# First layer's rows through the messages' tile, reciprocals a beat earlier, and the last layer work seven beats later

**Profile.** The page is one execution under the profiler, slowest core; times in us unless marked ns, Lnnn a source line. Parts: engine busy times, 40 slices in busy tenths (PEclk is TensorE's granted clock), DMA queues, the critical chain, the costliest instruction groups (busy, mean ns, idle before and its releaser), DMA issues. The chain is left out here.

```text
span 1291.2 us, 16429 instructions
## 1 busy us (share of the span) xinstructions
PE 1068.5 (83%) x5888; PEld 553.2 (43%) x5888; DVE 897.5 (70%) x1708; ACT 563.2 (44%) x814; POOL 322.6 (25%) x281
## 2 busy tenths in 40 slices
PE   3467876999989898898857557899999999999965
PEld 3134432443535353333222224555555555555532
DVE  5586588878877785675454534688888787888862
ACT  0114344554545454454643312455555544445441
POOL 3001012223322231222333200232223322223331
PEclk9678787998999899898969778999999999999988
DMA  6443444748475564542644341111211121122000
GB/s 193 129 139 105 123 141 128 220 133 263 123 232 187 161 176 94 153 131 75 203 155 167 99 183 46 58 66 66 78 70 65 66 82 66 65 79 86 34 17 33
DMA packets 77424, 151.56 MB, mean 117 GB/s; under 512 B 28768, under 2 KB 33504, under 8 KB 76320
## 3 DMA queue, kind: packets, MB, share of 16 engines
q1 hardware_dynamic: 59376, 95.71, 23.7%
q10 hardware_dynamic: 12096, 33.58, 7.7%
q0 software_dynamic: 5872, 21.24, 5.3%
HBM read 106.45 MB, written 44.04 MB: 117 GB/s over the span
## 5 line engine op out<-in xcount | busy, mean ns | idle before, releaser
L1055 DVE TENSOR_REDUCE NMAX<-pm 128x4 f32<-128x512 f32 x256 | 164.2, 684 | 97.1 <-PE pm L394 96.6
L720 ACT ACTIVATE PT<-ps,SCALE 128x512 f32<-128x512 f32 x256 | 161.0, 680 | 115.7 <-PE ps L394 112.7
L1478 PE MATMUL t_pa<-IT,t_XT 128*128 128x512 f16 x768 | 172.5, 381 | 1.5 <-DVE t_XT L1822 1.5
L394 PE MATMUL pm<-WU,IT 128*128 128x256 f16 x512 | 89.3, 292 | 61.2 <-DVE NMAX L1055 40.7
L394 PE MATMUL pw<-INV,W1MP 128*128 128x512 f16 x256 | 94.0, 409 | 49.1 <-DVE MSG L1086 49.1
L1731 POOL TENSOR_TENSOR t_RSTD<-t_VE,t_MHALF 128x1 f32<-128x1 f32 x48 | 33.8, 703 | 328.8 <-DVE t_VE L1776 328.8
L1478 PEld LDWEIGHTS t_pa<-IT,t_XT 128*128 128x128 f16 x768 | 75.4, 98 | 86.5 <-issue 2.0
L741 ACT ACTIVATE H<-pw,HBB,HSB 128x512 f32<-128x512 f32 x64 | 49.8, 778 | 129.1 <-PE pw L394 128.8
L394 PE MATMUL pw<-XW,W1P 128*128 128x512 f16 x384 | 99.5, 397 | 1.9 <-DVE XR L1103 1.9
L1646 ACT ACTIVATE t_XBF<-t_XB,t_NMR,t_RSTD 128x1024 bf16<-128x1024 f32 x16 | 19.8, 1240 | 170.8 <-DVE t_NMR L1780 170.8
L394 PEld LDWEIGHTS pm<-WU,IT 128*128 128x128 f16 x512 | 46.8, 101 | 110.6 <-issue 49.1
(11 more groups left out here) (262 smaller groups left out, 2098.4 us busy)
## 6 DMA issues: line engine op xcount, KB each, us to landing
head_messages<-MU SPq DMA_DIRECT2D x64, 256.0 KB, 3.2
WG<-in_ctx_t ACTq DMA_DIRECT2D x8, 1024.0 KB, 4.9
WD<-in_x ACTq DMA_DIRECT2D x8, 1024.0 KB, 6.5
q_parts<-WD SPq DMA_DIRECT2D x32, 256.0 KB, 2.8
IT<-q_parts SPq DMA_DIRECT2D x64, 128.0 KB, 3.1
XR<-in_x ACTq DMA_DIRECT2D x8, 1024.0 KB, 7.6
MSG<-head_messages SPq DMA_DIRECT2D x16, 512.0 KB
x<-XR ACTq DMA_DIRECT2D x16, 512.0 KB, 6.1
```

The lines of the kernel that those rows point to most:

```text
L394: return nc.tensor.matmul(dst, l, r, start=first, stop=last, **kw)
L720: nc.scalar.activation(PT[:, g % 2, 2 * j + e, :], ps[e][:], ACT.Exp, scale=SCALE[:, b % 3:b % 3 + 1]).then_inc(ps_read[e], 1)
L1055: nc.vector.tensor_reduce(NMAX[:, t:t + 2, 2 * p:2 * p + 2], pm[i][:].rearrange("p (t e k) -> p t e k", t=2, k=LAND), AX_X, ALU.max, negat ...
L1478: return nc.tensor.matmul(dst, l, r, start=first, stop=last, **kw)
```

**Starting point.**

- median of 3 runs: 1292.92 us (1291.0 to 1299.07)
- profiled execution, its own time: 1292.97 us
- profiled execution, span: 1291.2 us, mean granted TensorE clock 0.915
- PE busy: 1068.5 us, 83% of the span
- DVE busy: 897.5 us, 70%
- ACT busy: 563.2 us, 44%
- POOL busy: 322.6 us, 25%
- DMA: 151.56 MB, mean 117 GB/s

**Reference program.**

```python
def _L0_xattn_ref(x, source, ...):            # B=8, D=256, N=1024, 16 heads of DH=16, K=128
    q = conv1(x, to_q_w, to_q_b)
    k = conv1(source, to_k_w, to_k_b)
    v = k
    k = einsum('bdm,mk->bdk', k, proj_k); v = einsum('bdm,mk->bdk', v, proj_k)
    scores = einsum('bdhn,bdhk->bhnk', qh, kh) / DH ** 0.5
    prob = softmax(scores, axis=-1)
    msg = einsum('bhnk,bdhk->bdhn', prob, vh).reshape(b, D, N)
    msg = conv1(msg, merge_w, merge_b)
    h = concatenate([x, msg], axis=1)
    h = relu(batch_norm(conv1(h, mlp_w1, mlp_b1)))      # 512 rows
    return conv1(h, mlp_w2, mlp_b2)
x = x + tanh(g_xattn[0]) * _L0_xattn_ref(_layernorm(x), ctx_4096, ...)
x = x + tanh(g_ffn[0]) * (_layernorm(x) @ identity.T)
x = x + tanh(g_xattn[1]) * linear_attention(_layernorm(x), ctx_4096, ctx_4096)
x = x + tanh(g_ffn[1]) * quantized_gated_ffn(_layernorm(x), w_gate, w_up, w_down)
```

**Change tried.**

`norm_again` writes the normalised rows of both chunks into the two halves of `MSG` and no longer waits for `low_again` of the first chunk; both chunks are normalised in beat 1, and the low parts are taken in beats 2 and 3 instead of 3 and 4. The message loads into `MSG` now wait for the low parts; the broadcast load into `INV` waits instead for the last product of the first layer of the batch before. The loads of the sums stand by themselves in SP's list, ahead of `messages_out(s, 0)`. `invert` moves from the end of beat 4 to beat 3. On every engine the work of the two layers is called through `layers(*layer_beat(s, k))`: up to beat 7 of step 7 in its old place, after that seven beats later, so there is one more step. The second group of weight lots starts at beat 3 of step 8 instead of beat 7.

```diff
-        STEPS = range(-2, BATCH + 2)
+        STEPS = range(-2, BATCH + 3)
...
+        LATE, LATE_FROM = 7, BEATS * (BATCH - 1) + BEATS // 2
+
+        def layer_beat(s, k):
+            at = BEATS * s + k
+            if at < LATE_FROM:
+                return s, k
+            return divmod(at - LATE, BEATS) if at >= LATE_FROM + LATE else (-BATCH, 0)
...
-        SPLITS = ((BATCH - 1, 2, EARLY), (BATCH, 7, (*IT_LOTS,)))
+        SPLITS = ((BATCH - 1, 2, EARLY), (BATCH, 3, (*IT_LOTS,)))
...
-            def messages_in(b):
+            def sums(b):
...
                     sp.dma_start(SUMS[:], msg_dram[b % 2, :, DH, :]...).then_inc(sums_in, 16)
-                    if b:
-                        for u in (2 * HC - 2, 2 * HC - 1):
-                            i, n = pw_place[b - 1, 1, u]
-                            sp.wait_ge(pw_full[i], n + 1)
+
+            def messages_in(b):
+                if here(b):
+                    sp.wait_ge(xw_low, CH * (b + 1))
                     for c in range(CH):
                         sp.dma_start(MSG[:, c, :], msg_dram[b % 2, :, 8 * c:8 * c + 8, :]...).then_inc(msg_in, 16)
...  inverses(b)
                     sp.wait_ge(inv_out, 16 * (b + 1))
-                    sp.wait_ge(xw_low, CH * (b + 1))
+                    if b:
+                        for u in (2 * HC - 2, 2 * HC - 1):
+                            i, n = pw_place[b - 1, 1, u]
+                            sp.wait_ge(pw_full[i], n + 1)
                     sp.dma_start(INV[:], inv_dram...).then_inc(inv_in, 16)
...  SP's list
                 messages_out(s - 1, 7)
+                sums(s - 1)
+                messages_out(s, 0)
                 messages_in(s - 1)
-                messages_out(s, 0)
                 inverses(s - 1)
...  DVE: norm_again(b, c), low_again(b, c)
-                    else:
-                        dve.wait_ge(xw_low, CH * b + c)
-                    nc.vector.tensor_scalar(INV[:], XR[:, b % 2, c, :], ...).then_inc(xw_done, 1)
+                    nc.vector.tensor_scalar(MSG[:, c, :], XR[:, b % 2, c, :], ...).then_inc(xw_done, 1)
...
-                    nc.vector.tensor_tensor(XW[:, 1, c, :], INV[:], XW[:, 0, c, :], ALU.subtract).then_inc(xw_low, 1)
+                    nc.vector.tensor_tensor(XW[:, 1, c, :], MSG[:, c, :], XW[:, 0, c, :], ALU.subtract).then_inc(xw_low, 1)
...  DVE: the layers' work by beat, now called behind the rest of a beat
+            def layers(s, k):
+                if k in (2, 4, 6, 8):
+                    residual(s - 2, k // 2 - 1)
+                if k == 0:
+                    low_hidden(s - 2, 2 * HC - 1)
+                elif k == 1:
+                    norm_again(s - 1, 0)
+                    norm_again(s - 1, 1)
+                elif k == 2:
+                    low_again(s - 1, 0)
+                elif k == 3:
+                    low_again(s - 1, 1)
+                elif k == 6:
+                    scale(s - 1, 0)
+                elif k == 7:
+                    scale(s - 1, 1)
+                    low_messages(s - 1, 0)
+                elif k == 8:
+                    low_messages(s - 1, 1)
+                if k >= 9:
+                    low_hidden(s - 1, k - 9)
...
                 elif k == 3:
-                    low_again(s - 1, 0)
-                    norm_again(s - 1, 1)
+                    invert(s - 1)
...
+                layers(*layer_beat(s, k))
...  POOL
-                if k in (1, 3):
+                if k in (1, 2):
                     high_xw(s - 1, k // 2)
```

More of the change, by code:

```diff
@@ L590, in layer2 @@
                     last.then_inc(pw_full[i], 1)
+            def layers(s, k):
+                if k < 8:
+                    layer2(s - 2, k // 2, k % 2)
+                if k == 7:
+                    layer1(s - 1, 0, 0)
+                elif k >= 8:
+                    layer1(s - 1, k - 8, 1)
+                    if k < 15:
+                        layer1(s - 1, k - 7, 0)
             def beat(s, k):
@@ L609, in beat @@
                     query(s + 2, k - 3)
-                if k < 8:
-                    layer2(s - 2, k // 2, k % 2)
+                layers(*layer_beat(s, k))
                 if k == 4:
                     query(s + 2, 1)
[L614 to L619, removed]
                 if k in TURNS:
@@ L757, in high_part, with layers @@
                 nc.scalar.activation(lots[n][2][0], lot_view(staged(i), n), ACT.Identity, scale=UP[:, w:w + 1]).then_inc(w_high, 1)
+            def layers(s, k):
+                if k in (6, 10):
+                    store(s - 2, k // 8)
+                if k >= 8:
+                    relu(s - 1, k - 8)
+                if k == 11:
+                    load_xr(s)
             def beat(s, k):
@@ L769, in beat @@
                     query_high(s + 2, k - 3)
[L770 to L773, removed]
+                layers(*layer_beat(s, k))
                 if k == 8:
                     load_x(s + 3)
-                elif k == 11:
-                    load_xr(s)
                 if k in TURNS:
@@ L990, in norm_again @@
                         dve.wait_ge(scales, SCALES * (b + 1))
-                    else:
-                        dve.wait_ge(xw_low, CH * b + c)
-                    nc.vector.tensor_scalar(INV[:], XR[:, b % 2, c, :], MV[:, b, c, 0:1], RSX[:, b, c:c + 1], ALU.subtract, ALU.mult).then_inc(xw_done, 1)
+                    nc.vector.tensor_scalar(MSG[:, c, :], XR[:, b % 2, c, :], MV[:, b, c, 0:1], RSX[:, b, c:c + 1], ALU.subtract, ALU.mult).then_inc(xw_done, 1)
             def low_again(b, c):
@@ L1148, in beat @@
                     low_x(s + 2, 0)
-                    norm_again(s - 1, 0)
                 elif k == 2:
                     low_x(s + 2, 1)
-                    residual(s - 2, 0)
                     keys(s + 2)
                 elif k == 3:
-                    low_again(s - 1, 0)
-                    norm_again(s - 1, 1)
+                    invert(s - 1)
                 elif k == 4:
-                    residual(s - 2, 1)
                     key_parts(s + 2)
                     query_low(s + 2, 0)
-                    low_again(s - 1, 1)
-                    invert(s - 1)
                 elif k == 5:
                     query_low(s + 2, 1)
[L1165 to L1175, removed]
+                elif k in (6, 7):
+                    query_low(s + 2, k - 4)
                 elif k in (10, 11):
@@ L1269, in high_xw @@
                     pool.wait_ge(xw_done, CH * b + c + 1)
-                    nc.gpsimd.tensor_copy(XW[:, 0, c, :], INV[:]).then_inc(xw_high, 1)
+                    nc.gpsimd.tensor_copy(XW[:, 0, c, :], MSG[:, c, :]).then_inc(xw_high, 1)
             def add_bias(b):
@@ L1299, in high_hidden, with layers @@
                     nc.gpsimd.tensor_copy(HH[:, o, n], H[:, o, n]).then_inc(h_high, 1)
-            def beat(s, k):
-                if k in (0, 1):
-                    high_x(s + 2, k)
-                if k in (1, 3):
+            def layers(s, k):
+                if k in (1, 2):
                     high_xw(s - 1, k // 2)
@@ L1311, in beat @@
                     high_hidden(s - 1, k - 8)
+            def beat(s, k):
+                if k in (0, 1):
+                    high_x(s + 2, k)
+                layers(*layer_beat(s, k))
                 if k == 13:
@@ L1329, in beat @@
                         fetch_again(len(EARLY) + i)
-            for s in range(BATCH + 2):
+            for s in range(BATCH + 3):
                 for k in range(BEATS):
```

**Forecast.** It took VectorE and TensorE to run nearly without gaps in a middle step. About -3 us over six steps and +4 us in the tail gave +1 on 1293, so 1294 us, range 1279 to 1308.

**Effect.** The kernel now needs 4.2% more time.

The kernel got slower: 1349.29 us (1343.64 to 1353.12, 4 runs) against 1294.45 us before (1291.0 to 1299.07, 4 runs), a ratio of 1.0418, 95% interval 1.0361 to 1.0475. The profiled execution of after took 1353.12 us, its span 1351.3 us.

The account below looks back on a forecast made before the run.

Parts of the forecast that it names:

- the wait for the broadcast reciprocals: Middle step, VectorE before scaling: the one wait the change touches, 4.51 us idle, all that could be won there.
- VectorE otherwise runs nearly without gaps: Middle step: VectorE and TensorE both run nearly without gaps, apart from VectorE's 4.51 us wait for the broadcast reciprocals.
- the reciprocals and the low part would be ready about 4 us earlier: Middle step: reciprocals taken a beat earlier, they and the low part done near 423.6 instead of 427.5.
- these 4 us are just spent on the queue: Each step: reciprocals' store queued behind 1 MB of message loads; 0 to -1 us a step, -3 us over six.
- The strongest case for slower: Store and load 15 us every step, 3 us later in six, scores to 680: 1312 us; over 1% slower 0.20.
- At the end: Tail, batches 6 and 7: about +4 us; scores end near 677, batch 6's eight parts near 698 instead of 689.53.
- the scores would not run on while the messages are awaited: Batch 7's scores, without layer work: TensorE's idle of 15.72 and 18.96 us stays, scores end near 677.
- The reason given: Batch 7's scores: ScalarE's exponentials stand in line with weight splits, whose lots wait for VectorE, which waits for the broadcast.
- the stretch from batch 6's first layer to batch 7's: Tail: these 34.1 us shrink by some 5 us, with sums in early and last lots loaded before.

**Why the prediction was wrong.**

It said 1294 us, no change; the time rose to 1349 us. The main cause of that is an order in one DMA queue: because the normalised rows now lie in the messages' tile, the message loads wait for the low part and go out right in front of the store of the reciprocals, whose landing, on which the broadcast load waits, rises from 2.3 to 10.4 us in the median. With the store and the broadcast load put ahead of the message loads and all else as changed, the time fell from 1349.29 to 1323.57 us, so the order in the queue makes up 26 of the 55 us. With only the wait for the low part added, and the sums' loads and the first message store put ahead of it, the kernel before took 1352.97 instead of 1296.57 us. A second cause is the seven beats' delay with the new order within the beats: they alone made the kernel before 18.0 us slower.

- That the wait for the broadcast reciprocals is what the change touches in a step was right. In the kernel before DVE waited 63.7 us for it in all eight batches, in the changed one 86.1 us. That VectorE otherwise runs nearly without gaps was too strong: in the step of batch 3 it was busy 59.0 of 73.8 us, and another 9.9 us of it went into waits for PE's products.
- That the reciprocals and the low part would be ready about 4 us earlier was right: from `norm_again` to the point where both are done it is 13.5 us in a full step instead of 18.8, so 5.3 us were won.
- The step that failed is the next one: that these 4 us are just spent on the queue, 0 to -1 us a step. The queue was seen, and the 9.0 us that the store took in the last batch were named, but not what the store took in a full step. In the step of batch 3, and in those of batches 0 to 2, the broadcast load followed it after 1.5 us; of the 8.8 us from the reciprocals to the scaling about 7 were the broadcast load. In the changed kernel the broadcast load followed the store after 10.3 us in the step of batch 3. So the queue's price is 10.3 us less 1.5, that is 8.8 and not 4; with the 5.3 us won that makes a loss of 3.5 us a step from the store alone. SyncE's issue of the two message loads, which stands in front of the store too, took another 1.4 us (445.1 to 446.5). Measured were 5.3 us a full step. The rest is smaller than the 1.2 us a step that a kernel lost with only the delay and the new order within the beats.
- The strongest case for slower, store and load of 15 us in every step, named the right mechanism and gave it 3 us a step, with which it came to 1312 us. Its own terms give 1318: 18 us in six steps in place of -3, and 7 at the end in place of 4, with the scores 3 us later. In a full step it was 17.2 us from the issue of the store to the scaling (446.5 to 463.7), where the kernel before took 8.7 (427.6 to 436.3).
- At the end, the direction was right and the size was not: +4 us were forecast, +21.1 us came. The delay alone made this stretch 12.6 us longer, the changed tile and loads without the delay 6.9 us. That the scores would not run on while the messages are awaited was right, since ScalarE stood behind weight lots. The reason given, that the lots wait for VectorE's wait for the broadcast, is not that of the longest such wait, 13.1 us: the load of this lot was issued at 676.1, when VectorE was still at work (until 683.4), and its data had landed only at 689.2. The scores ended near 721 and not near 677, and only then did batch 6's products with the messages start.
- That the stretch from batch 6's first layer to batch 7's would shrink by 5 us, with the sums in early, was wrong: from the end of the one to the start of the other it grew from 34.1 to 40.3 us (742.95 to 783.25). In the changed kernel the sums' reciprocals of batch 7 were ready at 734.9, but their store went out at 760.5, behind the message loads, which waited for the low part. SyncE's issues there:

```profile
731.45 0.55 SPq L355 DMA_DIRECT2D SUMS<-head_messages  x1
759.23 1.22 SPq L361 DMA_DIRECT2D MSG<-head_messages  x2
760.54 0.40 SPq L368 DMA_DIRECT2D inverse_sums<-SUMS  x1
770.93 0.59 SPq L374 DMA_DIRECT2D INV<-inverse_sums  x1
```

  The reciprocals lay ready for 25.6 us, since SyncE issues in the order of its list, and the message loads ahead of the store waited for the low part until 759.2.

With the store and the broadcast load put first, the time stays 27 us above the kernel before measured beside it. The delay and the beats' order cost 18 us when taken alone. For the other 9 us the traces suggest a cause that no run isolates: the message loads, whose last packets in the kernel before end at 422.4 us in the step of batch 3, 5 us before the reciprocals are done, now go out beside the broadcast load, and the scaling waits for them, 61.3 us in all eight batches.

**What to carry to other kernels.**

Before a load is made to wait for something later, look at what stands behind it in the same queue: a small store on the way to the next wait pays for the whole transfer in front. Where two durations stand in one number (store and load, 8.8 us), take them apart by the issue times before the change is priced; the part that is small now is the one that can grow. And work moved out of a stretch in which one engine waits fills another gap only if the engine that feeds the stretch isn't waiting there too.

**What the runs showed of the hardware.**

The loads that set these waits keep only half of the DMA engines' time busy. Two stretches of the changed kernel near the end (us, busy us of PE, PEld, DVE, ACT and POOL, TensorE's clock, DMA share, GB/s), the first with the message loads in flight, the second with the broadcast load alone:

```profile
764.00:767.00 3.00, 3.00 (x9) 1.09 (x8) 0.00 (x0) 0.00 (x0) 0.00 (x0) 0.58 0.51 124
...
773.00:776.00 3.00, 0.00 (x0) 0.00 (x0) 0.00 (x0) 0.00 (x0) 0.00 (x0) 0.50 0.50 131
```

From the issue of the broadcast load, 512 KB, at 770.93 to the scaling at 777.79 PE, DVE, ACT and POOL did nothing. The Trainium skill, "DMA: Bandwidth & Descriptors", section "Why a DMA increments its semaphore by 16 and not by 1", says that a transfer is split over the largest number of engines up to 16 that divides the slowest dimension of both sides. For the broadcast's source, whose slowest dimension is 8 (`P // HEADS`), that would be 8 of 16, and the share of 0.50 agrees with it; the message loads have 8 rows there too (`8 * c:8 * c + 8`). That just half of the store's 128 packets had to wait behind the message loads fits this as well. No run here tried another shape.
